# A megakernel of two macaron layers: another order of all engines, and ScalarE's tables loaded by hand

**Profiler page.** The page is one execution under the profiler, slowest core; times in us unless marked ns, Lnnn a source line. Parts: engine busy times, 40 slices in busy tenths (PEclk is TensorE's granted clock), DMA queues, the critical chain, the costliest instruction groups (busy, mean ns, idle before and its releaser), DMA issues.

```text
span 280.9 us, 4654 instructions; the slowest of 8 cores (273.8 to 280.9 us)
## 1 busy us (share of the span) xinstructions
PE 242.8 (86%) x1463; PEld 195.6 (70%) x1463; DVE 179.4 (64%) x474; ACT 159.7 (57%) x324; POOL 138.0 (49%) x124
## 2 busy tenths in 40 slices
PE   8899999916609954989989999999899999999995
PEld 6788887803305422855746999988788898879994
DVE  1476349267998789779996627354497454875331
ACT  3467466996669852686844644461934467434450
POOL 2008564879733695119740264563317606470562
PEclk9979999986985699599999999999999999999999
DMA  3964811272533242123000000000000000000001
GB/s 67 304 141 138 236 47 37 63 265 86 144 85 113 93 122 85 46 75 122 29 1 2 0 2 0 0 2 1 2 0 1 2 0 4 1 0 2 0 4 37
DMA packets 9513, 16.58 MB, mean 59 GB/s; under 512 B 1288, under 2 KB 2832, under 8 KB 9360
## 3 DMA queue, kind: packets, MB, share of 16 engines
q1 hardware_dynamic: 9488, 16.27, 19.4%
HBM read 15.94 MB, written 0.33 MB: 58 GB/s over the span
## 4 chain that ended last, share of the span: by engine, by line
PE 53%; DVE 15%; ACT 12%; issue 10%; POOL 4%; DMA 4%; SPq 1%; DVEq 0%; ACTq 0%; POOLq 0%
PE y L767 14%; PE flow L681 9%; PE flow L682 8%; PE flow L683 8%; DVE decay L1163 6%; PE misc L741 3%; DMA x<-x_dram 3%; PE m_c L816 3%; ACT decay L990 2%; DVE scan L1170 2%; POOL val L1250 2%; ACT xn L883 1%; PE m_c L697 1%; PE misc L798 1%; DMA bc_sb<-bc_dram 1%
## 5 line engine op out<-in xcount | busy, mean ns | idle before, releaser
L1250 POOL TENSOR_TENSOR val<-val,spread_w 128x512 f32<-128x512 f32 x56 | 71.7, 1290 | 78.3 <-ACT spread_w L905 51.0
L681 PE MATMUL flow<-xt_hi,w_hi 128*128 128x256 f32 x240 | 77.1, 321 | 0.7 <-ACT val L913 0.5
L682 PE MATMUL flow<-xt_lo,w_hi 128*128 128x256 f32 x240 | 68.4, 285 | 0.0
L683 PE MATMUL flow<-xt_hi,w_lo 128*128 128x256 f32 x240 | 68.2, 284 | 0.0
L767 PE MATMUL y<-val,w_down 128*128 128x256 f32 x240 | 61.0, 383 | 0.8 <-POOL val L1250 0.6
L1099 DVE TENSOR_TENSOR val<-val,flow 128x512 f32<-128x512 f32 x56 | 38.0, 685 | 31.7 <-PE flow L683 20.6
L681 PEld LDWEIGHTS flow<-xt_hi,w_hi 128*128 128x128 f32 x240 | 46.3, 193 | 5.0 <-DVE xt_lo L1040 1.4
L767 PEld LDWEIGHTS y<-val,w_down 128*128 128x128 f32 x240 | 42.0, 190 | 8.2 <-POOL val L1250 2.2
L913 ACT ACTIVATE val<-flow 128x512 f32<-128x512 f32 x60 | 34.9, 597 | 21.6 <-PE flow L683 14.0
L682 PEld LDWEIGHTS flow<-xt_lo,w_hi 128*128 128x128 f32 x240 | 46.4, 193 | 0.6 <-issue 0.2
L1259 POOL TENSOR_TENSOR scan<-dtu,bc_sb 128x512 f32<-128x512 f32 x32 | 40.0, 1270 | 13.4 <-PE m_c L816 9.7
(11 more groups left out here) (152 smaller groups left out, 306.6 us busy)
## 6 DMA issues: line engine op xcount, KB each, us to landing
bc_sb<-bc_dram SPq DMA_DIRECT2D x32, 256.0 KB, 3.2
stage<-split_dram SPq DMA_DIRECT2D x15, 256.0 KB, 4.6
w_down<-down_dram SPq DMA_DIRECT2D x1, 1152.0 KB, 7.8
w_down<-down_dram SPq DMA_DIRECT2D x1, 768.0 KB, 9.3
sel<-sel_dram SPq DMA_DIRECT2D x1, 288.0 KB, 8.4
stage<-split_dram SPq DMA_DIRECT2D x1, 264.0 KB, 5.6
proj<-proj_dram SPq DMA_DIRECT2D x1, 257.5 KB, 3.8
x<-x_dram SPq DMA_DIRECT2D x2, 128.0 KB, 5.1
```

What stands on the lines that cost most here:

```text
L681: nc.tensor.matmul(out, w[0], xs[0], start=True, stop=False)
L682: nc.tensor.matmul(out, w[0], xs[1], start=False, stop=False)
L683: return nc.tensor.matmul(out, w[1], xs[0], start=False, stop=True)
L1250: tt(v, v, spread_of(s), ALU.mult).then_inc(cb_pool, 1)
```

**Timings so far.**

| | before |
|---|---|
| time, median of 3 runs | 279.46 us (279.21 to 280.45) |
| span of the profiled execution (slowest core) | 280.9 us |
| PE busy | 242.8 us (86%) |
| DVE busy | 179.4 us (64%) |
| ACT busy | 159.7 us (57%) |
| POOL busy | 138.0 us (49%) |
| spans of the eight cores | 273.8 to 280.9 us |

**Task.**

```python
x = x + 0.5 * moe0(layernorm(x))            # 8 experts, top 2, hidden 192
x = x + mamba(layernorm(x))                 # inner 256, 16 states, 4 taps
x = x + 0.5 * moe0(layernorm(x))            # the same weights again
x = x + 0.5 * moe1(layernorm(x))            # 8 experts, top 2, hidden 256, plus a shared one
x = x + spectral_attention(layernorm(x))    # DFT of q, k, v, unit magnitude, cumulative sum
x = x + 0.5 * moe1(layernorm(x))

def mamba(x):                               # per token t
    x_in, z = split(x @ W_in.T)
    u = silu(conv4(x_in) + conv_b)
    dt_lo, B, C = split(u @ W_xproj.T)
    dt = softplus(dt_lo @ W_dt.T + b_dt)
    h = h * exp(dt * -exp(A_log)) + dt * B * u    # for each of 16 states, in order of t
    y = (sum over states of h * C + u * D_skip) * silu(z)
    return y @ W_out.T
```

**Change tried.** All engines get another order: every list of PLAN has new numbers, while the steps stay the same. Before each ScalarE step that computes Silu or Tanh, Exp or Ln, or Sqrt, the program looks which table set it loaded last, and loads the step's set if it is another; this stands ahead of the step's waits. There are three sets: one for Silu and Tanh, one for Exp and Ln, one for Sqrt. With loads by hand there are no automatic ones. Copy, Identity, Abs, Relu and Square have no load of their own, but the step that takes the absolute value (m_dt) asks for the set of Exp and Ln. The numbering of steps is now done in the order of TensorE, and the count of GpSimd's scalings in their own order. The diff below leaves out some lists of PLAN.

The numbers of a list go through its steps in order, and through each step's engines. In a "mamba" list the last two are TensorE and ScalarE of the z gate (m_z), the fifteenth to seventeenth DMA, TensorE and ScalarE of m_xp; "states" begins each state with its Exp on ScalarE (m_exp); "split" has for each weight chunk the next load, the high part on ScalarE and the low part.

```diff
--- before.py
+++ after.py
@@ -64,70 +64,69 @@
 PLAN = {
...
-    "prep2": (377, 379, 383, 387, 388, 391, 393, 398, 408, 401, 413, 420, 421),
...
-    "mamba0": (124, 130, 133, 136, 138, 141, 143, 145, 148, 151, 155, 157, 160, 172, 183, 175, 180, 186, 191,
-        193, 203, 209, 204, 222),
...
-    "mamba1": (241, 246, 248, 250, 256, 265, 267, 270, 277, 284, 285, 287, 291, 296, 309, 301, 308, 313, 319,
-        339, 345, 347, 402, 406),
...
-    "states1": (354, 322, 351, 357, 361, 330, 355, 369, 363, 365, 333, 362, 378, 372, 373, 375, 342, 364, 385,
-        382, 381, 392, 348, 368, 397, 390, 389, 396, 359, 371, 404, 410, 415, 418, 366, 380,
-        422, 419, 417, 424, 376, 384, 430, 428, 426, 432, 386, 399, 437, 442, 439, 445, 394,
-        436, 452, 448, 449, 454, 414, 441, 465, 458, 459, 462, 423, 457, 469, 474, 476, 483,
-        433, 460, 487, 479, 482, 485, 446, 467, 494, 491, 503, 497, 453, 471, 504, 501, 512,
-        505, 463, 496, 510, 517, 516, 522, 520, 525, 528, 535, 538),
...
-    "split": (22, 10, 19, 35, 17, 31, 37, 26, 34, 60, 47, 55, 71, 64, 67, 86, 77, 82, 95, 84, 88, 117, 103,
-        114, 149, 142, 146, 178, 144, 173, 201, 174, 185, 254, 184, 205, 210, 217, 216, 225,
-        242, 268, 292, 294),
...
-    "warm": (0, 1, 2, 4, 7, 9, 13, 14, 16, 18, 20, 33, 39, 49, 63, 121, 140, 182, 206, 207),
...
-    "late_warm": (689, 690, 691, 692, 693, 698, 699),
...
+        "prep2": (363, 367, 370, 372, 377, 379, 382, 393, 399, 395, 405, 410, 415),
...
+        "mamba0": (110, 116, 119, 121, 125, 126, 130, 132, 136, 139, 141, 144, 147, 151, 157, 153,
+        154, 159, 163, 166, 173, 179, 191, 195),
...
+        "mamba1": (230, 236, 238, 240, 245, 247, 250, 255, 258, 264, 270, 273, 278, 281, 295, 283,
+        292, 297, 307, 319, 326, 329, 352, 354),
...
+        "states1": (342, 306, 335, 345, 349, 312, 340, 353, 356, 360, 322, 344, 365, 357, 359, 364,
+        333, 350, 373, 371, 366, 380, 341, 369, 385, 383, 378, 388, 348, 374, 391, 401, 403, 411,
+        358, 381, 416, 409, 419, 417, 362, 386, 421, 426, 444, 430, 375, 402, 440, 428, 450, 435,
+        387, 408, 445, 452, 467, 457, 406, 442, 463, 453, 475, 461, 414, 454, 469, 474, 481, 482,
+        429, 464, 490, 488, 503, 492, 436, 479, 494, 498, 507, 502, 456, 495, 508, 501, 511, 505,
+        465, 497, 521, 514, 516, 524, 518, 527, 531, 535, 541),
...
+        "split": (19, 15, 17, 24, 20, 22, 39, 28, 35, 52, 40, 46, 160, 53, 62, 172, 57, 64, 177,
+        113, 120, 269, 134, 155, 287, 222, 272, 433, 244, 276, 459, 368, 392, 462, 376, 396, 447,
+        468, 530, 551, 536, 573, 557, 594),
...
+        "warm": (0, 1, 2, 4, 7, 9, 11, 13, 16, 18, 37, 47, 115, 192, 196, 199, 203, 204, 216, 219),
...
+        "late_warm": (186, 303, 687, 693, 696, 702, 849),
...
@@ -276,6 +275,12 @@
     "a_kv": ("dve",), "a_cum": ("pe",), "a_o": ("dve",), "a_t": ("pe", "act"), "a_i": ("pe", "dve")}
 
 
+GATE_TABLE, SCAN_TABLE, ROOT_TABLE = "silu_and_others", "natural_log_exp_and_others", "sqrt_and_others"
+TABLE_OF = {"uh": GATE_TABLE, "rt_a": GATE_TABLE, "m_u": GATE_TABLE, "m_z": GATE_TABLE,
+            "m_sp": SCAN_TABLE, "m_exp": SCAN_TABLE, "m_dt": SCAN_TABLE,
+            "a_mag": ROOT_TABLE}
+
+
 def program_steps():
 
 
@@ -286,7 +291,7 @@
         for s in chain:
             s.at = {e: next(plan) for e in engines_of(s)}
         steps.extend(chain)
-    steps.sort(key=lambda s: min(s.at.values()))
+    steps.sort(key=lambda s: s.at.get("pe", min(s.at.values())))
     number(steps)
     order = {e: sorted((s for s in steps if e in s.at), key=lambda s: s.at[e]) for e in ENGINES}
     flow_banks(order)
@@ -351,6 +356,10 @@
     xt_at, prep_of = {}, {}
     in_at, spec_at, cum_at, t_at = {}, {}, {}, {}
     norms, updates = [], [0] * len(SPAN_STARTS)
+    for s in sorted((s for s in steps if s.kind == "cb"), key=lambda s: min(s.at.values())):
+        s.by_pool = weighs_on_pool(s.b)
+        cbs[s.by_pool] += 1
+        scaled[s.b] = s.by_pool, cbs[s.by_pool]
     for s in steps:
         s.misc, s.mc = banks["misc"], banks["mc"]
         kind = s.kind
@@ -385,10 +394,6 @@
             uses[s.b] = s.buf, s.no + 1
         if kind == "rt_c":
             prep_of[s.call] = s.no
-        if kind == "cb":
-            s.by_pool = weighs_on_pool(s.b)
-            cbs[s.by_pool] += 1
-            scaled[s.b] = s.by_pool, cbs[s.by_pool]
         if kind in ("down", "ye"):
             s.first = s.k == PAIR_ORDER[s.layer][0]
             s.last = s.k == PAIR_ORDER[s.layer][-1]
@@ -871,8 +876,19 @@
 
         @block.scalar
         def _(act):
+            loaded = [None]
+
+            def table(name):
+
+                if loaded[0] != name:
+                    nc.scalar.preload_act_table_set(name)
+                    loaded[0] = name
+
+            table(GATE_TABLE)
             for s in steps["act"]:
                 k = s.kind
+                if k in TABLE_OF:
+                    table(TABLE_OF[k])
                 if k == "w_split":
                     hi, lo, staged = chunk(s.t)
                     act.wait_ge(w_loaded[s.t % STAGES], 16 * (s.t // STAGES + 1))
```

More of the change, by code:

```diff
@@ L66 @@
 PLAN = {
[29 rows of a table removed]
-    "split": (22, 10, 19, 35, 17, 31, 37, 26, 34, 60, 47, 55, 71, 64, 67, 86, 77, 82, 95, 84, 88, 117, 103,
-        114, 149, 142, 146, 178, 144, 173, 201, 174, 185, 254, 184, 205, 210, 217, 216, 225,
-        242, 268, 292, 294),
-    "setup": (170, 500, 506, 508, 515, 518),
-    "warm": (0, 1, 2, 4, 7, 9, 13, 14, 16, 18, 20, 33, 39, 49, 63, 121, 140, 182, 206, 207),
-    "spread": (56, 59, 62, 66, 70, 73, 79, 81, 91, 94, 96, 98, 109, 112, 126, 128, 152, 154, 156, 159, 161,
[6 rows of a table removed]
-    "pairs": (23, 41, 27, 48, 61, 74, 40, 45, 52, 58, 68, 87, 46, 54, 57, 69, 76, 92, 65, 75, 72, 78, 85, 100,
[21 rows of a table removed]
-    "late_warm": (689, 690, 691, 692, 693, 698, 699),
[29 rows of a table added]
+        "split": (19, 15, 17, 24, 20, 22, 39, 28, 35, 52, 40, 46, 160, 53, 62, 172, 57, 64, 177,
+        113, 120, 269, 134, 155, 287, 222, 272, 433, 244, 276, 459, 368, 392, 462, 376, 396, 447,
+        468, 530, 551, 536, 573, 557, 594),
+        "setup": (123, 466, 473, 480, 509, 512),
+        "warm": (0, 1, 2, 4, 7, 9, 11, 13, 16, 18, 37, 47, 115, 192, 196, 199, 203, 204, 216, 219),
+        "late_warm": (186, 303, 687, 693, 696, 702, 849),
+        "spread": (63, 66, 70, 73, 76, 78, 82, 85, 87, 89, 94, 96, 101, 103, 114, 117, 140, 143,
[6 rows of a table added]
+        "pairs": (23, 27, 29, 38, 69, 77, 26, 32, 33, 42, 75, 84, 43, 48, 56, 67, 80, 90, 50, 55,
[20 rows of a table added]
 }
```

**Effect.** New time over old: 1.0278, so slower.

| | before | after |
|---|---|---|
| time, median | 279.78 us (5 runs, 279.21 to 280.45) | 287.32 us (5 runs, 286.88 to 288.99) |
| ratio | | 1.0278, 95% interval 1.0249 to 1.0307: slower |
| span of the profiled execution (slowest core) | 280.9 us | 287.2 us |
| spans of its eight cores | 273.8 to 280.9 us | 281.3 to 287.2 us |
| PE busy | 242.8 us | 245.8 us |

The prediction was 275.3 us. The change made the kernel slower by 7.5 us.

A forecast was written before the change was run, and what follows sets the result against it. TensorE was taken as the limit after about 130 us, the first span's states before. Table loads 4.0 plus splits 1.5 less 1.3 exposed gave net 4.2 us off 279.46: 275.3 us, range 270.0 to 279.5.

The forecast's parts named there:

- counter-case: New order holds PE back where it is the limit; silus and scans queue for 6 us: about 281.5 us, slower 0.15.
- The first span's states are where time can be won, and the rest shifts forward nearly in full.: Before about 130 us, expert pairs wait for the first span's 16 states; time taken out there shifts the rest forward.
- Three table loads around the first softplus, 3.05 us won by one set for Exp and Ln.: First softplus: two of three loads on the chain go, 2.45 us; the first moves ahead of m_dt's wait, 0.6 us hidden.
- The return to Exp after the second softplus, 0.95 us.: Second span's softplus: the load returning to Exp leaves the chain of waits, 0.95 us won.
- Splits of weight chunks move behind the states, 1.5 us.: Splits on ScalarE and GpSimd move behind the states, GpSimd being at 9.65 of 10 us between 60 and 70: 1.5 us won.
- A pair of loads comes back for the second span's z gate, 1.3 us exposed.: Second span's z gate stands between two Exp steps: a pair of loads returns, 2.6 us, of which 1.3 counted as exposed.
- The way named in which it could end slower: Up to four first halves of pairs issue before second halves; second span's states queue for 6 us: about 281.5 us, slower 0.15.

**Why the prediction was wrong.**

The forecast was 4.2 us faster, 275.3 us; the kernel became 7.5 us slower, 287.3 us.

**The main cause of the outcome is the new order of the engines, not the table loads.** With the hand-made loads and the old order the median core took 273.4 us, 2.6 us less than the kernel before (276.0); with the new order added it took 283.8 us. The order costs 10.4 us. The step that failed is what the sum made of the order: it stood there as a gain of 1.5 us, because splits of weight chunks move away from a full GpSimd, and what the order costs stood at nothing outside one counter-case. Two places in it account for 6.0 us, shown by undoing them alone and together:

- VectorE stands still behind GpSimd. The eight tap instructions of the second span's convolution now fall into a stretch where GpSimd works without a gap (two low parts of weight chunks and three drives). Four taps took 5.73 us in place of 1.67 us. Holding GpSimd until the taps were done brought them back to 1.66 us and the median core to 280.5 us, 3.3 us less. VectorE is busy for 9.6 of 10 us around there and also runs the scans of the first span's states, so the loss delays them: with GpSimd held they ended 3.3 us earlier.
- TensorE stands still behind a PSUM bank that VectorE holds. In the attention of each span the selector product for an expert pair now comes directly behind the cumulative sum, whose bank VectorE sets free after a long run of its own. PE waited 2.0 us for it in the first span, behind which the granted clock fell to half for 3.4 us, and 1.2 us in the second. With three of these selector products moved behind first halves of pairs the wait was 0.3 us, the clock full, and the median core took 280.6 us, 3.2 us less.

With both undone the core took 277.8 us. The other 4.4 us of the order are open.

Step by step (a call is one expert layer on one span; the eight of them are numbered 0 to 7):

- "The first span's states are where time can be won, and the rest shifts forward nearly in full." The second half of this missed: behind 130 us it was taken that TensorE is the limit, so that nothing there would change but for a counter-case. In fact the median core lost 5.4 us in the profiles between the end of call 3, at about 175 us (3.7 us late), and the end of the last call (9.1 us late). An engine that is busy for 48.9 of 50 us is fed by an order that happens to fit; it isn't safe from another one.
- "Three table loads around the first softplus, 3.05 us won by one set for Exp and Ln." Right in its mechanism: with the loads alone the first Exp of the states began 2.7 us earlier.
- "The return to Exp after the second softplus, 0.95 us." This term doesn't show. With the loads alone the median core gained 2.6 us in all, no more than the first softplus gives, and the first span's last Exp, behind the second softplus, was only 1.7 us earlier. Behind it ScalarE then waited 0.79 us for a scan of VectorE (core 4), so a likely reason is that the scans hid its pause; no run took this load away by itself.
- "Splits of weight chunks move behind the states, 1.5 us." This is where the sum went wrong. They did move: GpSimd is busy for 7.5 of 10 us between 60 and 70 us in place of 9.65. But its sum of work is the same (138.0 and 138.2 us), two of the low parts landed just on the taps, and with both places above undone the new order still costs 4.4 us, so no gain of 1.5 us shows. At the taps it counted what VectorE does at the same time, and not how much GpSimd has to do.
- "A pair of loads comes back for the second span's z gate, 1.3 us exposed." The pair is there, at 106.59 and 108.58 us on the slowest core; 17 loads were read from the order and 17 were found, against 15 with the hand-made loads and the old order. Its price by itself was not measured.
- The way named in which it could end slower, the order holding PE back where it is the limit, was the right kind. The reason given, up to four first halves of pairs ahead of their second halves, so that silus and scans queue in the second span's states for 6 us, was not the one: from the end of the first span's states to the end of call 3 the gap to the kernel before grew by only 0.9 us. The order before also has up to four such halves open, at 4 places of TensorE's queue, the new one at 7. (By its own terms that case ends at 279.46 - 4.2 + 6 = 281.3 us, not 281.5.)

The Trainium skill, "SBUF — State Buffer", section "Who interferes with whom", has the rule for the taps: a VectorE instruction with two inputs in SBUF contends with a GpSimd instruction that reads SBUF, and whoever starts first has the shared port for the whole instruction. By that rule the taps (inputs x_in and work, both in SBUF) should stand, and the multiplications that read one input from PSUM should not. The trace agrees: the taps took up to 1518 ns in place of 477 ns, while the 56 gate multiplications, which read a PSUM bank, took 683 ns in the changed kernel and 685 ns in the one before. The scans of the states, whose decays lie in PSUM, bear it out too: over the eight cores, those of the first span that found GpSimd at work took 681 ns, those with GpSimd idle 678 ns. Had each two-input instruction of VectorE been set beside GpSimd's row of the same time, the collision could have been suspected; where the new order would put them could not be read from the profile before.

**What stays open.** The last 4.4 us. By the stage times they don't sit in one place: against the old order with hand-made loads, the kernel with both places undone is, in the profiled executions, 1.3 us behind at the end of call 1, 2.2 at the end of call 2, 3.1 at the end of call 4, 4.0 at the end of call 5 and 4.9 at the end. VectorE's other stoppages beside GpSimd are a candidate: with both places undone its instructions still lose 15.9 us (median core, counted beyond the quickest tenth of each one's own line and form), against 6.6 us with the old order and the hand-made loads. The small layer norm step that makes the shift (inputs moments and rstd) alone stood 4.6 us in sum on core 4 with GpSimd held during the taps, against 1.1 us in the kernel before. This was only read, and not tested. The same holds for the bunching of weight loads between 50 and 70 us (293 GB/s between 60 and 70 us) on top of the broadcasts that the states need.

**What to carry to other kernels.**

Separate a reordering from the local improvement that comes with it: the loads by hand were worth 2.6 us a core, the order cost four times that. When GpSimd and VectorE both work on SBUF, lay their rows of the same time side by side; an instruction that takes three times its usual time is a stoppage that counts as busy, and leaving GpSimd idle for a few microseconds can be the faster order. In an engine's queue, don't put a step that needs a shared bank directly behind the one whose bank another, busy engine sets free; any independent work between them fills the wait.

**What the runs showed of the hardware that was not expected.**

- Holding GpSimd back by 4.15 us made the median core 3.3 us faster: four taps went from 5.73 to 1.66 us.
- The tensor_scalar taps with one SBUF tensor input (L1152) were slow as well beside a GpSimd instruction, 1.68 us for two in place of 0.71 us.
- PE's wait of 2.03 to 2.07 us in an otherwise full stretch went with 3.4 us at a granted clock of 0.5 (1.2 GHz) on each of the eight cores, which began between 0.3 us ahead of its end and 1.0 us behind it. The wait alone doesn't settle it: with GpSimd held during the taps the same wait of 2.03 to 2.06 us stood on all eight cores, and the clock fell on four of them. The wait of 1.22 us in the second span (core 4, 244.7 us) was not followed by a fall.
- A table load that stands ahead of its step's wait can cost nothing: one at 79.80 us was followed by 6.09 us of idle before the Silu for which it was made.
